# Slope tables in parts, projections sooner, and every fourth probability block of the second head summed on VectorE

### What is the reference?

```python
q = _l2norm(q) * q_scale                      # q, k: [2, 16, 2048 (+2 null keys for k), 64]
k = _l2norm(k) * k_scale
sim = jnp.einsum('bhid,bhjd->bhij', q, k) * 8.0
bias = -jnp.abs(jcol[None, :] - irow[:, None])
sim = sim + slopes * bias
sim = jnp.where(causal[None, None], -neg, sim)
attn = jax.nn.softmax(sim, axis=-1)
out = jnp.einsum('bhij,bhjd->bhid', attn, v)
return out.transpose(0, 2, 1, 3).reshape(b, n, h * dh) @ Wout
```

### What does the change do?

It has five parts. Pairs before the last: VectorE used to add all blocks of the second head in the last query group; now it adds the blocks with `jt % 4 == 3` of the second head in groups 1 to 3, and GpSimd the rest, so that an add waits for the add before it on either engine. The slope tables are filled in four pieces per pair, at times of their own, and the maxima wait for each piece separately. The small tables `tab_k`, `tab_g` follow in two pieces, later. Projections of pairs 1 to 15 are planned 2.5 steps sooner, and the scores that read a turned part are planned 4.4 steps after the turn where it was 3.2. The reciprocal of the denominators is planned 0.75 steps sooner, and the output product of the last query group 1.5 steps later.

```diff
--- before.py
+++ after.py
@@ -74,6 +74,7 @@
             k0 += w
     UNITS = len(units)
     SLOTS = NG + 1
+    FIRST_WIDE = min(n for n in range(UNITS) if not units[n][4])
     last_unit = [max(n for n in range(UNITS) if units[n][0] // G == ig) for ig in range(NG)]
     WR = 512 + NN
 
@@ -81,15 +82,18 @@
 
     PB = 6
     AB = 3
-    DVE_SUMS = ((NG - 1, 1),)
     LAST_DVE_SUMS = ((NG - 1, 0), (NG - 1, 1))
-    summed, so_far = [], [0, 0]
+    summed, before_sum, so_far = [], [], [0, 0]
     for n in range(PAIRS * PAIR):
         hd, ig, jt, _, _ = block_of(n % PAIR)
-        on_dve = (ig, hd) in (DVE_SUMS if n < PAIR * (PAIRS - 1) else LAST_DVE_SUMS)
+        if n < PAIR * (PAIRS - 1):
+            on_dve = hd == 1 and ig > 0 and jt % 4 == 3
+        else:
+            on_dve = (ig, hd) in LAST_DVE_SUMS
         adds = jt > 0 or ig == 0
         so_far[on_dve] += adds
         summed.append((on_dve, so_far[on_dve]))
+        before_sum.append(summed[n - 2] if jt > (1 if ig else 0) else None)
     for n in range(PAIRS * PAIR):
         hd, ig, jt, _, _ = block_of(n % PAIR)
         if jt == 0 and ig > 0:
@@ -153,7 +157,7 @@
                 at(s1, "turn", t, g)
                 at(s1 + 0.8, "keep", t, g)
                 at(s1 + 0.8 + 0.1, "copy_low", t, g)
-                halves[(t, g)] = s1 + 3.2
+                halves[(t, g)] = s1 + (3.2 if t == 0 else 4.4)
 
     def maxima(t, first, step):
         due = first - step
@@ -186,8 +190,8 @@
             at(s0, "sums", t, ig)
             at(s0 + 0.4, "keep_l", t, ig)
             at(s0 + 0.4 + 0.1, "turn_l", t, ig)
-            at(s0 + 3.15, "inv_l", t, ig)
-            at(s0 + 3.15 + 0.1, "spread_l", t, ig)
+            at(s0 + 2.4, "inv_l", t, ig)
+            at(s0 + 2.4 + 0.1, "spread_l", t, ig)
 
             at(s0 + 10.3 + (0.5 if t == PAIRS - 1 else 0), "divide", t, ig)
 
@@ -198,7 +202,7 @@
             for k in range(G // 2):
 
                 last = t == PAIRS - 1
-                w0 = turn_of(max(sums_at[(t, ig)] + 11.4 + (3.5 if last else 0),
+                w0 = turn_of(max(sums_at[(t, ig)] + 11.4 + (3.5 if last else 1.5 if ig == NG - 1 else 0),
                                  wout_from[0] + (1.1 if last and ig == NG - 1 else 2.8)))
                 wout_from[0] = w0
                 at(w0, "wout", t, ig, k)
@@ -309,10 +313,12 @@
     t0 = max(shifts[(0, ig)] - 2 * blocks.index((ig, 0, 128, 0)) for ig in range(NG))
     for t in range(PAIRS):
         attend(t, t0 + PAIR * t)
-        at(t0 + PAIR * t - 45.9 if t else -13.75, "tables", t)
-        at(t0 + PAIR * t - 45.0 if t else -11.0, "tables_k", t)
+        for hd in range(2):
+            at(t0 + PAIR * t - 45.9 if t else -13.75, "tables", t, hd, True)
+            at(t0 + PAIR * t - 43.5 + 2 * hd if t else -13.5, "tables", t, hd, False)
+            at(t0 + PAIR * t - 39.5 + 1.0 * hd if t else -11.0, "tables_k", t, hd)
     for t in range(1, PAIRS):
-        project(t, t0 + PAIR * t - 77.5, 5.0)
+        project(t, t0 + PAIR * t - 80.0, 5.0)
     for t in range(1, PAIRS):
         maxima(t, t0 + PAIR * t - 46.1, 2.0)
     for t in range(PAIRS):
@@ -551,6 +557,7 @@
         nk_in = sem("nk_in")
         low_in = [sem(f"low_in{i}") for i in range(PG)]
         tab_ready = sem("tab_ready")
+        tabr_ready = sem("tabr_ready")
         tabk_ready = sem("tabk_ready")
         a_ready = sem("a_ready")
         a_read = sem("a_read")
@@ -868,7 +875,8 @@
                 a = acc[0:rows, i % AB, c0:GW]
                 p = probs[0:rows, n % PB, 0:GW - c0]
                 pool.wait_ge(exp_done, n + 1)
-                need(pool, sum_pool, count - 1)
+                if before_sum[n]:
+                    pool.wait_ge(sum_dve if before_sum[n][0] else sum_pool, before_sum[n][1])
                 if jt == (1 if ig else 0):
                     need(pool, l_ready, (i - AB) // 2 + 1)
                 if ig == 0 and jt == 0:
@@ -1030,25 +1038,25 @@
                 need(act, o_read, o)
                 nc.scalar.activation(rl[:, :], shared_of("sums", t, ig)[:, :], ACT.Copy).then_inc(l_read, 1)
 
-            def tables(t):
+            def tables(t, hd, right):
                 if t == 0:
                     act.wait_ge(c_pool, POOL_MASK[0])
-                need(act, a_read, 2 * UNITS * t)
-                for hd in range(2):
-                    hh = 2 * (t % NP) + hd
-                    slope = slopes[:, hh:hh + 1]
+                need(act, a_read, 2 * UNITS * t - (1 - hd if right else 0))
+                hh = 2 * (t % NP) + hd
+                slope = slopes[:, hh:hh + 1]
+                if right:
+                    nc.scalar.activation(tab_r[:, hd, :], pos[:, :], ACT.Identity, bias=back[:, hh:hh + 1], scale=slope).then_inc(tabr_ready, 1)
+                else:
                     nc.scalar.activation(tab_l[:, hd, :], pos[:, 0:512], ACT.Copy, scale=slope).then_inc(tab_ready, 1)
-                    nc.scalar.activation(tab_r[:, hd, :], pos[:, :], ACT.Identity, bias=back[:, hh:hh + 1], scale=slope).then_inc(tab_ready, 1)
-
-            def tables_k(t):
+
+            def tables_k(t, hd):
                 if t == 0:
                     act.wait_ge(c_pool, POOL_ALL[0])
                 need(act, aug_ready, NG * t)
-                for hd in range(2):
-                    hh = 2 * (t % NP) + hd
-                    slope = slopes[:, hh:hh + 1]
-                    nc.scalar.activation(tab_k[:, hd, :, :], key0[:, :, :], ACT.Copy, scale=slope).then_inc(tabk_ready, 1)
-                    nc.scalar.activation(tab_g[:, hd, :], group_pos[:, :], ACT.Copy, scale=slope).then_inc(tabk_ready, 1)
+                hh = 2 * (t % NP) + hd
+                slope = slopes[:, hh:hh + 1]
+                nc.scalar.activation(tab_k[:, hd, :, :], key0[:, :, :], ACT.Copy, scale=slope).then_inc(tabk_ready, 1)
+                nc.scalar.activation(tab_g[:, hd, :], group_pos[:, :], ACT.Copy, scale=slope).then_inc(tabk_ready, 1)
 
             def store_y(b, e):
                 act.wait_ge(yt_ready, T // 2 * b + e + 1)
@@ -1226,11 +1234,13 @@
             def max_(t, n):
                 it, c, k0, w, diag = units[n]
                 if n == 0:
-                    dve.wait_ge(tab_ready, 4 * (t + 1))
                     need(dve, mk_ready, NG * t)
-                    for hd in range(2):
+                for hd in range(2):
+                    if n == 0:
+                        dve.wait_ge(tabr_ready, 2 * t + hd + 1)
                         link(nc.vector.tensor_tensor(tab_r[:, hd, WR - 128 - NN:], tab_r[:, hd, WR - 128 - NN:], mask_a[:, :], ALU.add))
-                for hd in range(2):
+                    if n == FIRST_WIDE:
+                        dve.wait_ge(tab_ready, 2 * t + hd + 1)
                     tab = tab_r[:, hd, WR - w:] if diag else tab_l[:, hd, 0:w]
                     dve.wait_ge(a_ready, 2 * (UNITS * t + n) + hd + 1)
                     nc.vector.tensor_tensor_reduce(bank(A0 + hd)[:, 0:w], bank(A0 + hd)[:, 0:w], tab, 1.0, NEG, ALU.add, ALU.max,
@@ -1266,7 +1276,8 @@
                 a = acc[0:rows, i % AB, c0:GW]
                 p = probs[0:rows, n % PB, 0:GW - c0]
                 dve.wait_ge(exp_done, n + 1)
-                need(dve, sum_dve, count - 1)
+                if before_sum[n]:
+                    dve.wait_ge(sum_dve if before_sum[n][0] else sum_pool, before_sum[n][1])
                 if jt == (1 if ig else 0):
                     need(dve, l_ready, (i - AB) // 2 + 1)
                 if ig == 0 and jt == 0:
```

### What did one profiled run look like?

One profiled execution on the slowest core, in us unless ns is written; L12 is line 12 of the kernel. 1 busy time (PEld: TensorE's weight loads), 2 busy tenths in 40 slices (PEclk: granted clock), 3 DMA queues, 4 the chain that ended last, 5 costly groups with the idle time before them and its releaser, 6 DMA issues.

```text
span 2523.9 us, 48025 instructions
## 1 busy us (share of the span) xinstructions
PE 2303.4 (91%) x13545; PEld 1200.5 (48%) x13545; DVE 1789.2 (71%) x4950; ACT 1435.2 (57%) x3108; POOL 1550.0 (61%) x1614
## 2 busy tenths in 40 slices
PE   3689999999999999999999999999999999989898
PEld 3334444444444444444444444444444444448787
DVE  4677677776677779867677776767677769676545
ACT  4555565656565656656565656565656556435452
POOL 6365665666587757566566766665757576660725
PEclk9899999999999999999999999999999999989999
DMA  2000111111111001111111101010001000323654
GB/s 50 20 20 16 33 35 29 37 27 39 28 50 31 22 22 35 24 37 26 29 35 28 31 18 27 16 28 16 22 18 26 18 18 14 91 71 111 192 164 135
DMA packets 155915, 106.57 MB, mean 42 GB/s; under 512 B 63952, under 2 KB 139856, under 8 KB 155664
## 3 DMA queue, kind: packets, MB, share of 16 engines
q1 hardware_dynamic: 147984, 82.53, 12.7%
q0 software_dynamic: 7680, 20.98, 2.7%
HBM read 52.94 MB, written 33.29 MB: 34 GB/s over the span
## 4 chain that ended last, share of the span: by engine, by line
PE 51%; DVE 14%; issue 10%; POOL 8%; DMA 7%; ACT 5%; SPq 4%; POOLq 0%; ACTq 0%; DVEq 0%
PE ps L1610 13%; PE ps L1594 7%; PE ps L1595 5%; PE ps L1567 5%; DVE ps L1236 5%; PE ps L1539 4%; PE ps L1632 4%; PE ps L1536 3%; POOL rnorm L859 2%; POOL acc L878 2%; DMA rl<-l_row 2%; DVE tqk L1210 2%; DMA l_row<-l_col 2%; PE ps L1697 2%; PE ps L1683 2%
## 5 line engine op out<-in xcount | busy, mean ns | idle before, releaser
L878 POOL TENSOR_TENSOR acc<-acc,probs 128x512 f32<-128x512 f32 (+4 forms) x929 | 913.9, 984 | 358.8 <-ACT probs L1024 278.2
L1024 ACT ACTIVATE probs<-ps,btab 128x512 f32<-128x512 f32 (+4 forms) x1408 | 758.6, 586 | 600.6 <-PE ps L1595 347.8
L1236 DVE CUSTOM_DVE_ANT_0 ps<-ps,tab_l 128x512 f32<-128x512 f32 (+1 forms) x896 | 567.5, 674 | 289.5 <-PE ps L1567 286.7
L1610 PE MATMUL ps<-probs,arena 128*64 128x512 f32 (+4 forms) x2816 | 638.0, 525 | 22.3 <-DVE otf L1288 22.2
L1594 PE MATMUL ps<-arena 128*128 128x512 f16 (+4 forms) x1408 | 474.2, 339 | 20.1 <-ACT probs L1024 18.4
L1595 PE MATMUL ps<-arena 128*128 128x512 f16 (+9 forms) x1408 | 468.2, 335 | 0.0
L1594 PEld LDWEIGHTS ps<-arena 128*128 128x128 f16 (+1 forms) x1408 | 135.1, 96 | 529.9 <-issue 324.1
L1236 DVE CUSTOM_DVE_ANT_0 ps<-ps,tab_r 128x258 f32<-128x258 f32 (+2 forms) x512 | 208.1, 447 | 175.6 <-PE ps L1567 175.0
L1567 PE MATMUL ps<-arena 64*128 64x512 f16 (+4 forms) x1408 | 243.0, 339 | 91.7 <-DVE mx L1236 50.2
L1539 PE MATMUL ps<-wqkv,xT 128*128 128x256 f32 (+1 forms) x1088 | 286.6, 387 | 0.0
L859 POOL TENSOR_TENSOR rnorm<-nsq,minus_half 128x8 f32<-128x8 f32 x144 | 229.5, 1593 | 12.0
(11 more groups left out here) (182 smaller groups left out, 3150.5 us busy)
## 6 DMA issues: line engine op xcount, KB each, us to landing
arena<-arena SPq DMA_DIRECT2D x512, 32.0 KB, 1.9
rl<-l_row SPq DMA_DIRECT2D x128, 128.0 KB, 2.9
x_rows<-arena SPq DMA_DIRECT2D x78, 128.0 KB, 2.2
tqk<-x_rows SPq DMA_DIRECT2D x78, 128.0 KB, 2.4
y_rows<-arena SPq DMA_DIRECT2D x78, 128.0 KB, 1.7
wqkv<-in_Wkv SPq DMA_DIRECT2D x32, 128.0 KB, 2.7
arena<-in_w SPq DMA_DIRECT2D x16, 256.0 KB, 3.7
out<-h SPq DMA_DIRECT2D x8, 512.0 KB, 3.4
```

Of the source, the lines that this page charges most:

```text
L878: pool.tensor_tensor(a, probs[0:rows, (n - 2) % PB, 0:GW] if first else a, p, ALU.add).then_inc(sum_pool, 1)
L1024: nc.scalar.activation(probs[0:rows, n % PB, 0:w], bank(S0 + n % 2)[0:rows, 0:w], ACT.Exp, bias=btab[0:rows, hh, z:z + 1]).then_inc(exp_do ...
L1236: nc.vector.tensor_tensor_reduce(bank(A0 + hd)[:, 0:w], bank(A0 + hd)[:, 0:w], tab, 1.0, NEG, ALU.add, ALU.max, mx[:, hd, it, c:c + 1]).th ...
L1610: mm(bank(O0 + o % 2)[DH * hd:DH * hd + DH, c0:GW], vt[t % 2][0:rows, jt, hd, :], probs[0:rows, n % PB, 0:GW - c0], start=(jt == 0), stop= ...
```

### What were the times without the change?

| | before |
|---|---|
| median time, 2 runs | 2528.55 us (2526.62 to 2530.47) |
| the profiled execution | 2525.6 us |
| its span in the profile | 2523.9 us |
| TensorE matmul (PE) busy | 2303.4 us, 91% |
| VectorE (DVE) busy | 1789.2 us, 71% |
| ScalarE (ACT) busy | 1435.2 us, 57% |
| GpSimd (POOL) busy | 1550.0 us, 61% |
| mean granted TensorE clock | 0.984 of full speed |

### Did it help?

The kernel now needs 2.6% more time.

The change made the kernel slower: 2594.72 us against 2528.55 us, two runs each, ratio 1.0262 with a 95% interval of 1.0218 to 1.0306. The forecast was 2491 us, in a range of 2450 to 2540 us.

The account below looks back on a forecast made before the run. TensorE was taken to bound the kernel. Gains of 22, 14 and 8 us, together about 44 us, less 7 us for handed-over adds, net 37 us, gave 2491 us, between 2450 and 2540 us.

Parts of the forecast that it names:

- TensorE bounds the kernel, and only its idle time can be won: In the fifteen head pairs before the last, TensorE is busy 91%; only its 104.5 us of idle can be won.
- Projections sooner take 22 us off the idle for the arena's DMA: TensorE's waits for arena halves: sooner projections and later-planned scores remove about two thirds of 33.2 us, 22 us.
- The earlier reciprocal takes 14 us off the idle for the divided output: Divide's 24.2 us wait for the reciprocal row: sending it sooner takes 14 us off TensorE's 21.0 us idle.
- Nine adds instead of sixteen take 76 us of work off VectorE, 8 us off TensorE: VectorE's adds: 5.1 us less per pair, some 76 us over fifteen pairs; only 8 us counted on TensorE.
- The hand-over of adds costs 7 us, and could cost 81: GpSimd and VectorE waiting for each other's adds: charged 7 us; at 0.6 us for 135 adds, 81 us.
- The way to a slower kernel: GpSimd's late adds hold VectorE's maxima, then TensorE's score banks: 81 us, time 2566 us; chance 0.08 for slower by over 2%.

### Why was the prediction wrong?

The main cause of the slowdown is two moves that meet. The sooner projections put the copies of a turned part ahead of the fetch of the softmax denominators on the DMA queue, in two of four query groups, where the fetch then went out 1.6 us after the denominators were ready instead of 0.03 us; the earlier reciprocal put the reciprocal of those denominators ahead of a pair of row maxima on VectorE. Each engine works in its planned order, so VectorE stands at the reciprocal until the late fetch lands, maxima whose scores are ready wait behind it, and TensorE waits for their score banks. These two moves alone, in the kernel before, took it to 2606.8 us (ratio 1.0285, 1.0263 to 1.0306), the whole loss; the reciprocal alone gave 0.9970 and the projections alone 1.0119. With the changed kernel's fetch put ahead of the copies again, and nothing else, the time fell from 2594.72 us (ratio 1.0262) to 2546.95 us (1.0056), and TensorE's idle for the maxima, from 240 to 2140 us, from 111.5 to 80.7 us. The kernel before had 32.8 us, and with the sooner projections alone 103.9 us, so the meeting is not the whole of that idle time.

- **TensorE bounds the kernel, and only its idle time can be won.** The first half held. The second did not: 38.5 of the 68.3 us by which the span grew are the same 13545 matmuls taking longer, at a mean granted clock of 0.966 instead of 0.984. The sum had no term for it. One wait of 1.76 us for the maxima was followed by some 6 us at half clock.
- **Projections sooner take 22 us off the idle for the arena's DMA.** The idle fell by more, from 33.2 to 1.1 us; with the projections alone it fell to 7.0 us. This step failed in that the move was counted as a gain only. It shifts all that follows a projection: most sums of squares went from behind a pair of maxima to ahead of one, and the copies ahead of the fetch. Alone it took 54.4 us off TensorE's idle for the arena, the divided output and exponentials, put 71.1 us on that for the maxima, and cost 1.2%.
- **The earlier reciprocal takes 14 us off the idle for the divided output.** This is the step that failed most: VectorE's own wait at the moved reciprocal was put at nothing. In the changed kernel the move cost about 45 us (2594.72 us, and 2550.02 us with the reciprocal alone put back). The idle did vanish (21.0 us to none), but not for that reason: with the reciprocal alone earlier it was 23.4 us, and with the projections alone sooner 4.9 us. What the reciprocal waits for was not asked: it needs a DMA that is under way, and stood 89.1 us for it. The kernel before showed no wait there, which meant that the reciprocal came late enough, not that there was room.
- **Nine adds instead of sixteen take 76 us of work off VectorE, 8 us off TensorE.** VectorE's adds fell by 83.4 us. That its whole busy time fell by 76.2 us, just the forecast, is luck: with the sooner projections alone, and all adds kept, it fell by 48.6 us. The 8 us on TensorE were not tested by themselves. Work was not what delayed the maxima most; the order was. VectorE is less busy than before and holds TensorE up more.
- **The hand-over of adds costs 7 us, and could cost 81.** VectorE waited 0.2 us for GpSimd's adds and GpSimd 8.3 us for VectorE's. GpSimd's own adds grew by 87.7 us, near the 103 us forecast, and off the path as said. The way to a slower kernel was named in the right shape (VectorE stands in order, maxima queue behind it, TensorE waits for its banks), but with the wrong wait in front. The two moves above, without any handed-over add, cost as much as the whole change.

The Trainium skill, page "PSUM — Partial Sum Buffer", section "Engine vs sequencer instructions", says that the queues of ScalarE, VectorE and GpSimd are strictly first in, first out. The traces agree: at 1112.22 us the reciprocal had waited 1.65 us, and the maxima started only behind it.

The Trainium skill, page "DMA: Bandwidth & Descriptors", section "Anatomy of one DMA — SWDGE (gpsimd) path", says that a wait for a semaphore happens on the issuing sequencer, before the DMA is handed on. The trace agrees for this queue, which SyncE issues: with the fetch put ahead of the copies, SyncE's sequencer stood 442.9 us, in 56 waits, for ScalarE to write the denominators, and then issued the fetch.

Open is the rest, 0.6 to 0.9% above the kernel before once the reciprocal or the fetch is put right. With the fetch put right it is no longer idle time: from 240 to 2140 us TensorE's idle time was 100.9 us, where the kernel before had 105.9 us, but over the whole span the same matmuls took 2322.6 us instead of 2303.4 us, at a mean granted clock of 0.975 instead of 0.984. Why the clock fell without more idle time was not isolated. The projections alone cost 1.2%, and VectorE's long waits at the sums of squares suggest their new order; but with the sums of squares behind the maxima again the changed kernel took 2582.62 us (1.0220, an interval that overlaps the 1.0262 of the change), and together with the reciprocal put back 2552.47 us, no gain over the 2550.02 us with the reciprocal alone. That move also made VectorE 54.4 us busier, so it does not clear the sums of squares. What else the sooner projections disturb was not isolated. Undoing the projections, the adds, the table pieces or the later scores within the changed kernel was not tried.

### What carries over to other kernels?

Where a plan time sets only an order, ask of each moved piece which neighbour it passes, on its own engine and on the DMA queue, and what it will then wait for with what behind it. A wait that reads zero says nothing of how near the next position is: here a move of 0.75 steps put the reciprocal, and with it a DMA under way, in front of ready work. And moves made together are to be tried together and apart: one was harmless alone and cost some 50 us beside the other.

### What did the hardware show unexpectedly?

Short waits can cost twice. Around a TensorE idle of 1.76 us in the changed kernel the granted clock went from 1.00 over 0.77 to 0.50, stayed there for about 6 us of full work, and came back to 1.00. In stretches of 10 us from 240 to 2190 us, the shortfall of the granted clock (one minus clock, times 10 us) adds up to 18.7 us before the change and 51.0 us after it; with the fetch put ahead of the copies it is 35.9 us. It does not follow the sum of the idle time, which in that last case was no larger than before the change. The Trainium skill, page "TensorE: Matmul & The Clock Gate", section "What's actually happening", has two rates for the array, 1.2 and 2.4 GHz, chosen by how busy it has been; the stretches at 0.50 and at 1.00 agree with that.

A large sum of waits can cost nothing: 74.5 us of VectorE standing at the reciprocal, in 54 waits of 1.4 us, left the kernel at 0.9970 of its time, while 89.1 us in 41 waits of 2.2 us went with the loss.
